# Moving the shared expert's down product, the start of the routing and the order of the second attention in a four-stage fused layer pair

**Profiler page.** How to read it: one execution, slowest core, us unless ns; L and a number is a source line. 1 busy time by engine, 2 the same in 40 slices (tenths; PEclk the granted TensorE clock), 3 DMA queues, 4 the chain that set the end, 5 groups by cost and what they waited for, 6 DMA issues and landing times. The chain is left out here.

```text
span 1274.8 us, 16545 instructions
## 1 busy us (share of the span) xinstructions
PE 959.2 (75%) x5499; PEld 797.2 (63%) x5499; DVE 725.5 (57%) x1684; ACT 434.6 (34%) x810; POOL 284.5 (22%) x225
## 2 busy tenths in 40 slices
PE   5989989989976530567676446676586899999998
PEld 3867867858755420456565323343454899999898
DVE  7266667586576889322223259767866644444443
ACT  4564455364542310111111004344253332322331
POOL 0423304214100000578888701101100000000000
PEclk9998999999987665787878768778677899989999
DMA  8004000000000032488878561000000000000000
GB/s 279 4 1 142 2 1 1 1 1 1 1 1 21 21 97 60 114 176 171 179 168 180 82 247 60 1 3 1 0 1 1 1 1 18 1 17 0 16 1 17
DMA packets 58944, 66.47 MB, mean 52 GB/s; under 512 B 5069, under 2 KB 55687, under 8 KB 58119
## 3 DMA queue, kind: packets, MB, share of 16 engines
q1 hardware_dynamic: 45236, 46.45, 11.5%
q0 software_dynamic: 12288, 18.88, 8.4%
q10 hardware_dynamic: 1363, 0.37, 0.1%
HBM read 48.13 MB, written 17.56 MB: 52 GB/s over the span
## 5 line engine op out<-in xcount | busy, mean ns | idle before, releaser
L2016 PE MATMUL bank<-gu_hi,xnT_split 128*128 128x352 f32 x640 | 163.8, 329 | 4.0 <-DVE soft L1224 4.0
L485 POOL TENSOR_TENSOR q_lo<-soft,q_hi 128x512 fp32r<-128x512 f32 x64 | 93.2, 1457 | 237.8 <-ACT soft L1362 237.7
L2016 PEld LDWEIGHTS bank<-gu_hi,xnT_split 128*128 128x128 f32 x640 | 114.0, 191 | 4.9 <-DVE soft L1224 4.6
L496 POOL DMA_INDIRECT xg<-table,src_now x64 | 64.0, 1000 | 203.9 <-DVE src_now L951 184.7
L506 POOL DMA_INDIRECT acc<-y,dst_now x64 | 102.3, 1599 | 26.0 <-issue 19.6
L2016 PE MATMUL bank<-gu_lo,xnT_split 128*128 128x352 f32 x320 | 104.1, 325 | 0.0
L1224 DVE SCALAR_TENSOR_TENSOR soft<-sg,combine_w,bank 128x176 f32<-128x176 f32 x160 | 56.3, 394 | 69.9 <-PE bank L2016 64.3
L724 DVE COPY qT<-bank 128x512 f32<-128x512 f32 x64 | 44.2, 690 | 89.5 <-PE bank L1723 88.4
L971 DVE TENSOR_SCALAR y<-bank,xg 128x256 f32<-128x256 f32 x64 | 28.0, 479 | 102.2 <-PE bank L1843 96.8
L1567 ACT ACTIVATE sg<-bank 128x352 f32<-128x352 f32 x80 | 37.1, 465 | 126.2 <-PE bank L2016 120.4
L1830 PEld LDWEIGHTS bank<-xgT,w_gu 128*88 128x88 f32 x512 | 72.9, 187 | 6.7 <-issue 4.4
(11 more groups left out here) (273 smaller groups left out, 2251.8 us busy)
## 6 DMA issues: line engine op xcount, KB each, us to landing
w_gu<-in_L_ffn_w_gu SPq DMA_DIRECT2D x32, 352.0 KB
w_dn<-in_L_ffn_w_down SPq DMA_DIRECT2D x32, 176.0 KB
acc<-zeros SPq DMA_DIRECT2D x2, 2176.0 KB, 11.2
acc_rows<-acc SPq DMA_DIRECT2D x8, 512.0 KB, 4.9
gu<-in_L_gu SPq DMA_DIRECT2D x1, 3520.0 KB, 13.9
table<-xw SPq DMA_DIRECT2D x4, 640.0 KB
wo<-in_L_xattn_Wo SPq DMA_DIRECT2D x2, 1024.0 KB, 15.3
wq<-in_L_xattn_Wq SPq DMA_DIRECT2D x1, 2048.0 KB, 17.7
```

The source lines that it names most:

```text
L485: pool.tensor_tensor(q2_lo[:, h % 3, :], q2[h % 2], q2_hi[:, h % 3, :], ALU.subtract).then_inc(q2_split, 1)
L496: pool.indirect_dma_start(xg[:, q, e, :], None, table, bass.IndirectOffsetOnAxis(ap=src_now[:, q, e:e + 1], axis=0)).then_inc(xg_loaded[q] ...
L2016: mm = pe.matmul(b[:, 0:2 * F1], v[:, c, j * P:(j + 1) * P], w[:, c, p, o, :], start=(n == 0), stop=(n == len(terms) - 1))
```

**Timings so far.**

| what | value |
|---|---|
| median of 3 runs | 1276.44 us (1275.23 to 1278.02) |
| the profiled execution | 1276.61 us, its span 1274.8 us |
| TensorE (PE) matmul, busy | 959.2 us (75%) |
| VectorE (DVE), busy | 725.5 us (57%) |
| ScalarE (ACT), busy | 434.6 us (34%) |
| GpSimd (POOL), busy | 284.5 us (22%) |
| TensorE / VectorE busy from 733 to 770 us | 16.63 / 22.88 us |
| TensorE / VectorE busy from 980 to 1275 us (mixture) | 277.51 / 138.13 us |

**Computes.**

```python
# x: (8, 256, 256), 2048 tokens; ctx: (8, 64, 128); four residual stages
x = x + tanh(g_xattn[0]) * attention_0(layernorm(x), ctx)   # 16 heads of 128
x = x + tanh(g_ffn[0])   * ffn_0(layernorm(x))              # below
x = x + tanh(g_xattn[1]) * attention_1(layernorm(x), ctx)   # 16 heads of 16, below
x = x + tanh(g_ffn[1])   * ffn_1(layernorm(x))              # 8 experts + shared, dense

def ffn_0(x):                        # 64 experts, 8 per token, capacity 128
    idx, w = route(x)                # sigmoid, 4 of 8 groups, 8 of 64 experts
    return moe_experts(x, idx, w) + (silu(x @ sh_gate) * (x @ sh_up)) @ sh_down

def attention_1(x, y):               # the last 16 keys of y have their own weights
    q = ln(x @ Wq + bq); k = ln(y_main @ Wk + bk); k_dca = ln(y_dca @ Wk_dca + bk_dca)
    return (softmax(q k / 4) v + softmax(q k_dca / 4) v_dca) @ Wo + bo
```

**Modification.** The shared down product of all four groups is made behind the last expert, from products that are kept in a larger `sh_h`, and its sixteen adds to x with it. The routing's scratch tiles move from `soft` into the space of `acc_rows`, and the first routing pass no longer waits for the end of the first attention: VectorE's last two residual adds stand inside that pass. GpSimd makes its mask before the experts. The first group's keys are projected, normed and transposed ahead of the queries, with a deviation of their own. In the second attention the order of softmax, projections, deviation and output is another one on TensorE, VectorE and ScalarE.

```diff
@@ -155,9 +155,6 @@
         dst_idx = sb("dst_idx", [P, E0], I32)
-        sigs = soft[:, 3, 512:1024].rearrange("p (b n) -> p b n", b=2)
-        keys2 = soft[:, 2, 0:512].rearrange("p (j h e) -> p j h e", j=G, h=2)
-        part = [soft[:, n // 4, (n % 4) * 256:(n % 4 + 1) * 256] for n in range(16)]
@@ -199,6 +196,10 @@
         acc_rows = sb("acc_rows", [P, 2, NA, G, DIM], scope=rows)
+        route_t = acc_rows[:].rearrange("p b n j d -> p (b n) (j d)")
+        sigs = route_t[:, 3, 512:1024].rearrange("p (b n) -> p b n", b=2)
+        keys2 = route_t[:, 2, 0:512].rearrange("p (j h e) -> p j h e", j=G, h=2)
+        part = [route_t[:, n // 4, (n % 4) * 256:(n % 4 + 1) * 256] for n in range(16)]
         keyT = sb("keyT", [P, T // 2], scope=rows)
@@ -207,7 +208,7 @@
         sh_g = sb("sh_g", [I0, G * P], scope=second)
-        sh_h = sb("sh_h", [I0, G * P], scope=second)
+        sh_h = sb("sh_h", [I0, NG, G * P], scope=second)
         w_gu = sb("w_gu", [P, 4, 2, C, 2 * I0], scope=second)
@@ -506,39 +507,8 @@
-            pool.wait_ge(table_stored, 16 * (NG + 1))
...
-                pool.wait_ge(t_ring.free, T4 + TA * i + (TF - 2 if i is first_group else 2))
...
-            for n in range(NA):
-                pool.wait_ge(acc_added[n], 16 * 4 * NQ)
+            for e in ("pe", "act", "dve"):
+                pool.wait_ge(done1[e], 1)
             pool.memset(head_mask[:], 1.0).then_inc(mask_step, 1)
@@ -548,6 +518,37 @@
             pool.memset(ctx1T[:], 0.0).then_inc(mask_step, 1)
+            pool.wait_ge(table_stored, 16 * (NG + 1))
+            pool.wait_ge(zeroed, 16 * NA)
...
+                pool.wait_ge(t_ring.free, T4 + TA * i + (2 if i is first_group else 4))
@@ -758,12 +759,15 @@
             normed(0, EPS0)
+            first_group = 0
             def shared_product(i):
...
                     h = slice(half * 2 * P, (half + 1) * 2 * P)
-                    dve.tensor_tensor(sh_h[:, h], sh_g[:, h], qr.read(dve)[0:I0, 0:2 * P],
+                    at = sh_h[:, i, h] if i is first_group else sh_h[:, bass.ds(i, 1), h].rearrange("p o t -> p (o t)")
+                    dve.tensor_tensor(at, sh_g[:, h], qr.read(dve)[0:I0, 0:2 * P],
                                       ALU.mult).then_inc(q_ring.free, 1)
@@ -783,9 +787,6 @@
             divide(G - 1, T_LAST + 2 * (G - 1))
-            residual(NG - 1, G - 2, one_bank=True)
-            residual(NG - 1, G - 1, one_bank=True)
-            dve.wait_ge(o_read, 2 + NT)
             dve.drain().then_inc(done1["dve"], 1)
@@ -821,8 +822,6 @@
             dve.wait_ge(zeroed, 16 * NA)
-            for e in done1.values():
-                dve.wait_ge(e, 1)
             ROUTE_CHAIN = NORMED_CHAIN + 24 + 2 * G
@@ -830,9 +829,11 @@
-                dve.wait_ge(t_ring.free, T2 + TRF + TR * i)
+                dve.wait_ge(t_ring.free, T2 - T_HEADS + TRF if i is first_group else T2 + TRF + TR * i)
                 if not last:
                     normed(i + 1, EPS0)
+                if i is first_group:
+                    residual(NG - 1, G - 2, one_bank=True)
@@ -893,8 +894,9 @@
                                          op1=ALU.mult).then_inc(rows_ready, 1)
-                for j in range(G):
-                    residual(NG + i, j, i, 2)
+                if i is first_group:
+                    residual(NG - 1, G - 1, one_bank=True)
+                    dve.wait_ge(o_read, 2 + NT)
                 if not last:
@@ -904,7 +906,9 @@
             ROUTE_BASE += 1
-            with dve.Fori(0, NG - 1) as i:
+            first_group = 0
+            route(first_group, False)
+            with dve.Fori(1, NG - 1) as i:
                 route(i, False)
@@ -1018,13 +1022,14 @@
-            def deviation(i):
-                dve.wait_ge(q1_squared, i + 1)
-                ch.add(dve.tensor_reduce(qk1_stat[:, 0, :], qk1_sq[:], AX.X, ALU.add))
-                ch.wait()
-                ch.add(dve.tensor_scalar(qk1_stat[:, 0, :], qk1_stat[:, 0, :], 1.0 / D1, EPS1, ALU.mult, ALU.add))
-                ch.wait()
-                inverse_root(qk1_stat[:, 1, :], qk1_stat[:, 0, :], QK)
+            def deviation(squared, lo=0, hi=QK):
+                dve.wait_ge(q1_squared, squared)
+                v = qk1_stat[:, 0, lo:hi]
+                ch.add(dve.tensor_reduce(v, qk1_sq[:, lo:hi, :], AX.X, ALU.add))
+                ch.wait()
+                ch.add(dve.tensor_scalar(v, v, 1.0 / D1, EPS1, ALU.mult, ALU.add))
+                ch.wait()
+                inverse_root(qk1_stat[:, 1, lo:hi], v, hi - lo)
@@ -1037,7 +1042,8 @@
-            FRONT_CHAIN = NORMED_CHAIN + 2 + ROOT_CHAIN
+            KEYS_CHAIN = 2 + ROOT_CHAIN
+            FRONT_CHAIN = NORMED_CHAIN + KEYS_CHAIN
@@ -1096,47 +1102,45 @@
                 soft2_back(i, 0)
+                soft2_front(i, 2)
+                soft2_back(i, 1)
                 if not last:
                     project_keys((i + 1) % 2)
-                soft2_front(i, 2)
-                if not last:
-                    project_queries()
-                soft2_back(i, 1)
-                if last:
+                else:
                     split_weights(0)
...
                 soft2_back(i, 2)
-                attention_out(i, 0)
-                if not last:
-                    deviation(i + 1)
-                    scale_keys()
+                if not last:
+                    project_queries()
                 else:
...
                 if not last:
+                    deviation(i + 3)
+                attention_out(i, 0)
+                if not last:
+                    scale_keys()
                     scale_queries()
...
                 attention_out(i, 1)
-                if last:
+                if not last:
+                    row_stats(norm)
+                    row_roots(EPS0)
+                else:
                     split_weights(3)
+                attention_out(i, 2)
+                if not last:
+                    row_apply(norm)
+                else:
                     split_weights(4)
-                else:
-                    row_stats(norm)
-                if not last:
-                    row_roots(EPS0)
-                attention_out(i, 2)
-                if not last:
-                    row_apply(norm)
                 attention_out(i, 3)
...
             ch.at(ATT_BASE - 1)
-            for n in range(NA):
-                dve.wait_ge(acc_added[n], 16 * 4 * NQ)
             dve.wait_ge(w3_loaded, 16 * W3)
@@ -1152,21 +1156,31 @@
+            def shared_out(i):
+                for j in range(G):
+                    residual(NG + i, j, i, 2)
             project_keys(0)
+            shared_out(0)
+            deviation(1, G * H1, QK)
+            scale_keys()
+            for i in range(1, NG):
+                shared_out(i)
+            dve.wait_ge(o_read, 2 + 2 * NT)
             add_up(0)
...
             project_queries()
-            deviation(0)
-            scale_keys()
+            deviation(2, 0, G * H1)
             scale_queries()
...
             dve.wait_ge(acc_used, NA * NG)
-            assert ch.k == 1 + FRONT_CHAIN + NORMED_CHAIN
+            assert ch.k == 1 + FRONT_CHAIN + NORMED_CHAIN + KEYS_CHAIN
+            ATT_BASE += KEYS_CHAIN
             with dve.Fori(0, NG - 2) as i:
@@ -1435,7 +1449,7 @@
-            def front(i):
+            def front(i, alone=False):
@@ -1444,12 +1458,16 @@
                 ins.then_inc(t_ring.free, 1)
+                if not alone:
+                    tokens1_in()
+            def tokens1_in():
                 for c in range(C):
...
-            def squares(i):
-                act.wait_ge(q_ring.free, Q4 + QA * (i + 1))
-                act.activation(qk1_sq[:], qk1[:], ACT.Square).then_inc(q1_squared, 1)
+            def squares(i, lo=0, hi=QK):
+                act.wait_ge(q_ring.free, Q4 + QA * i + (QA if lo == 0 else 2))
+                act.activation(qk1_sq[:, lo:hi, :], qk1[:, lo:hi, :], ACT.Square).then_inc(q1_squared, 1)
@@ -1487,9 +1505,6 @@
                 tr.at(T4 + TF, TA, i)
-                if not last:
-                    front(i + 1)
                 def exponential(j):
@@ -1509,34 +1524,36 @@
                 exponential(1)
-                if last:
+                if not last:
+                    front(i + 1)
+                else:
                     mixture_front()
...
                     round_weights(0)
+                exponential(3)
+                if last:
+                    round_weights(1)
                 attn_out(1)
                 context_out(0)
-                context_out(1)
                 if not last:
...
                 else:
-                    round_weights(1)
-                exponential(3)
-                if last:
                     round_weights(2)
                 attn_out(2)
+                context_out(1)
+                attn_out(3)
                 context_out(2)
...
                     keys1_in()
+                    queries1_in()
                 else:
                     round_weights(3)
```

(83 more changed lines are left out.)

**Estimate beforehand.** It took VectorE's order of work and its waits as the bound, TensorE being idle about a third of each touched stage. Gains of 15.5, 2 and 18.5 us sum to 36 us, giving 1240 us, range 1224 to 1256.

**After the run.** Faster: a run takes 3.9% less time than it did.

The kernel after takes 1225.76 us (median of 4 runs, 1223.88 to 1231.18) beside 1275.97 us before: a ratio of 0.9611, 95% interval 0.9578 to 0.9643, so 50.2 us or 3.9% less. The spans of the two profiled executions, 1274.8 and 1223.6 us, differ by 51.2 us.

| stretch | before | after | gained |
|---|---|---|---|
| start to the list stage (VectorE's first MAX8 over `keyT`) | 472.15 | 455.15 | 17.0 |
| from there to the end of the last expert's rows on VectorE | 248.91 | 249.57 | -0.7 |
| from there to the second attention's first scores | 49.75 | 48.29 | 1.5 |
| three groups of the second attention, scores to scores | 163.4 | 133.9 | 29.5 |
| from the last scores to the end | 340.6 | 336.7 | 3.9 |

What follows compares the result with a forecast made beforehand.

Steps and rivals of the forecast that it cites:

- largest term: Second attention: new order puts softmax work into VectorE's waits; 18.5 us gained of the 36 us sum.
- the two waits: Second attention, VectorE: for the query projection ahead of the second softmax, and for the first output; about 4 us each.
- Routing: Routing stage: VectorE starts earlier, about 9.5 us, and passes lose the shared product's adds, 2 us each for three; sum 15.5 us.
- three passes without the four adds: Routing: the adds between passes, 2.5 us, go; TensorE's chain nearly closes the pass, so 2 us each.
- The adds behind the experts: Between experts and second attention: sixteen adds, about 10 us, fall in VectorE's wait for the last scatters; stretch nets 2 us.
- The early keys: Ahead of second attention: keys made early take masking and part of the root chain out of what follows; about 3 us.
- The second attention: Second attention: softmax work fills VectorE's waits; 5.5 us for each of three groups, 2 for the last, 18.5 us in all.
- the price of 5.5: Second attention: gain in us counted for each of three groups, from two waits of about 4 us less some given back.
- the late masking of the keys: Second attention: keys masked late give back some of what filling the two waits gains; no separate size.
- The way to the other side: Second attention: late keys hold scores back some 10 us in three groups, adds delay the first 10 more; about 1281 us; slower 0.02.
- The last stretch: Last group of the second attention to the end: 2 us gained.

**Why the prediction was right in direction and range, and where its sum was too small.**

The forecast was 1240 us, with 1224 to 1256 as the range; the kernel takes 1225.76, 50.2 us less than before where 36 were forecast, and only 1.8 us inside the lower bound. That the range held owes something to luck, as its largest term came out at almost twice its size. The main cause of the outcome is the new order of the second attention: with the old orders put back there and all the rest kept as changed, the kernel took 1262.2 us, 36.5 more.

The right stages were named, and of the two waits on which the largest term rests one was read rightly and one was not.

**Routing: 15.5 us forecast, 17.0 measured.** I read that VectorE could start 11.8 us earlier and took 2.3 off, because TensorE still had to finish the attention. The second pass in fact starts 11.8 us earlier (402.45 for 414.21). TensorE, with less of a pause behind the attention, worked at a granted clock of 0.88 in that stretch, 0.73 before. For three passes without the four adds I counted 2 us each. The two middle ones gave 2.35 and 2.3, the last only 0.6, since VectorE there stood 2.90 us for a store of table rows, 0.62 before. That wait was not foreseen.

**The adds behind the experts: net 2 us forecast, 1.5 measured.** I said that they would fall where VectorE waited anyway and would delay the adding up of the expert rows by perhaps 1 us. It starts 21.1 us behind the last expert's rows, 19.0 before, so 2.0 us later. With the shared product put back into the routing alone, the kernel took 1230.7 us (1229.3 to 1231.4), 5.0 more by the medians, with intervals that overlap. The early keys did what was said: the first group's masks were ready long before its queries, and the stretch from the add-up to the first scores shrank from 30.7 to 27.2 us. No run tried them alone.

**The second attention: 18.5 us forecast, 33.4 measured; this is the term of the sum that was mis-sized.** I counted 5.5 us for each of three groups and 2 for the last; measured are 9.8 on average and 3.9. The mechanism was right in the main: VectorE's waits were the time, for it is busy for 38.9 us in the second group before and 38.8 after, and its idle time fell from 15.4 to 4.7 us. One of the two waits was put down to the wrong piece. I said that VectorE waits about 4 us for the query projection ahead of the second softmax. That wait is 0.62 us in the second group, and the trace shows none over 0.25 us in the other two. The 4.44 us that the trace has ahead of it are for ScalarE's first exponential, and softmax work did not fill them: ScalarE's new order shortened them to 2.38 us, and with its old order put back they were 3.87. The other, for the first output, was read rightly (4.62 us) and is gone. Three more things were missing from the price of 5.5.

First, I counted two waits at 4 us each and took a part back. The second group has five waits of over half a microsecond, 12.9 us in all, and the wait for the second output (2.55 us) followed from the late fourth softmax, so that it went with it. With the first output, the deviation and the scaling of the keys put ahead of the fourth softmax again on VectorE alone, the kernel took 1244.0 us: 18.3 us more, 6.1 a group, for an order that costs VectorE itself a wait of 2.23 us. TensorE stood 8.64 us for that softmax, and its granted clock in the group fell from 0.88 to 0.82.

Second, I took TensorE's pieces at the durations that the rows showed, and they depended on the waits. In the kernel before, with 23 unread matmuls a group put into TensorE's pauses and no order changed, the granted clock in the three groups was 0.93 to 1.00, up from 0.72 to 0.81, and the kernel took 1265.8 us, 10.3 less; the three groups took 11.6 us less, where the change brought 29.5. So about two fifths of the groups' gain can be had through the clock alone, and in that kernel the waits of 4.4 and 4.1 us for the first exponential and the first output did not go away when the clock rose. In the changed kernel both come together (the granted clock went from 0.75 to 0.88 in the second group), and the runs do not say how its own 29.5 us divide. The traces have stretches at 0.50, where TensorE is nearly idle (2.28 us busy out of 50 in the list stage of the changed kernel), and at 1.00, where unread matmuls fill its pauses. By the Trainium skill, "TensorE: Matmul & The Clock Gate", section "What's actually happening", the engine has two clocks, 1.2 GHz when idle and 2.4 GHz when busy. By that, a value such as 0.75 is a mixture of these, and the two ends that the traces show agree with it.

Third, I let the late masking of the keys give some of the gain back, and it gave nothing back. GpSimd's masks take 4.04 us a group now, 5.97 before. In the second group they end at 840.69 us, 2.0 before the next scores at 842.64; in the kernel before that margin was 6.1 us. The way to the other side that I named, keys late by 10 us a group, did not occur.

What stays open is ScalarE's share. With its old order put back alone the kernel took 1229.6 us (1226.4 to 1232.4), too near to the 1225.8 us of the change for these runs to size it; its trace has 5.2 us more in three groups and only 1.0 us more in all. The last stretch gained 3.9 us, 2 forecast: 5.3 us in the last group, of which the mixture behind it gave 1.4 back. Why it did is open. Its first matmuls are slower in the trace (granted clock 0.83 in the first 10 us, 1.00 before). But the kernel with ScalarE's old order had 0.82 there and its mixture took 293.9 us, against 294.0 before and 295.4 after.

**What to carry to other kernels.**

When an engine is busy for the same time before and after and a stage is bound by its waits, add up all its waits in one period, not only the two largest, read for each what ended it, and follow a late result to the engine that stands for it: the wait comes back from there. Where TensorE pauses within a stage, price its pieces at both clock levels, since filling another engine's waits shortens TensorE's pauses too. A few unread matmuls in the pauses show what a higher clock alone can give, if they fit into the pauses: 23 a group gained 10.3 us, 67 lost 20.0.

**What the runs showed of the hardware that was not expected.**

GpSimd and VectorE slow each other down for some pairs of operations. Timeline of the kernel before, then of the kernel after, where GpSimd masks the keys:

```profile
867.18 2.14 DVE L1066 TENSOR_TENSOR soft<-soft,small 128x768 f32<-128x768 f32 x2
867.23 5.97 POOL L536 TENSOR_TENSOR k_blocks<-k1T,head_mask 128x512 f32<-128x512 f32 x4 [48.20 <-ACT k1T L1458]
869.24 2.06 DVE L1032 TENSOR_TENSOR qk<-qk,qk_stat 128x1024 f32<-128x1024 f32 x1
```

```profile
836.65 4.04 POOL L548 TENSOR_TENSOR k_blocks<-k1T,head_mask 128x512 f32<-128x512 f32 x4 [38.66 <-ACT k1T L1476]
...
838.30 0.42 DVE L603 TENSOR_SCALAR var<-mv 128x4 f32<-128x4 f32 x1
838.75 0.97 DVE L573 TENSOR_SCALAR rstd<-var 128x4 int32<-128x4 int32 x1
839.75 0.97 DVE L575 TENSOR_SCALAR rstd<-rstd 128x4 int32<-128x4 int32 x1
```

Before, the masks ran beside the softmax's and the queries' large products: 5.97 us for four masks, and 2.14 and 2.06 us for products that take 1.29 and 1.22 elsewhere. After, they run beside the row statistics: 4.04 us, and three small operations on 4 numbers a partition take 0.42, 0.97 and 0.97 us instead of 0.17. VectorE loses 1.7 us before and 1.9 after; GpSimd's 1.9 us are gained. By the Trainium skill, "SBUF — State Buffer", section "SBUF: two separate sides", the two engines share a pair of ports that one instruction holds for its whole length, taken by a VectorE operation in a two-port mode or with two inputs in SBUF (this one only against a GpSimd operation that reads SBUF), or by a GpSimd one. The trace fits that: four equal masks from 836.65 on would end at 837.66, 838.67, 839.68 and 840.69 us (an estimate from the 4.04 us), and the three small operations end at 838.72, 839.72 and 840.72, each just behind a mask.
